# Four cross-attention layers on one core: denominators behind half a projection, the activations' split behind the last maximum, new loads at two layer heads

## The chip, the cores and the metric

One core of a Trainium2 chip runs one program. Its engines work side by side and wait for one another through semaphores: TensorE (PE, with its weight loads as PEld), VectorE (DVE), ScalarE (ACT), GpSimd (POOL) and SyncE (SP), which here issues every DMA. The metric is the device time of one execution in microseconds (us).

## The reference

Four layers follow one another on x of 8 batches x 512 positions x 512 channels; every layer has 16 heads, and its keys and values come from one context of 8 x 512 x 1024:

```
layer 0:       q = x @ Wq (512 -> 1024, heads of 64); k, v = ctx @ Wk, ctx @ Wv
               p = softmax(q k^T / 8 + a bias on up to four key columns)
               x = x + (p v) @ Wo + bo
layers 1 to 3: q = rmsnorm(x) * w @ wq (512 -> 512, 16 heads of 32 on 4 shared
               key/value heads); p = softmax(q k^T / sqrt(32))
               x = x + (p v) @ wo
```

All of it is float32. The kernel holds most operands of its products as a high part, rounded to the matmul's format, and a low rest, and adds three products (high x high, high x low, low x high).

## The kernel before

**Stages.** `project_contexts` makes keys and values of all layers and leaves them in DRAM. Then `attention_layers` is called for layer 0 ("a0": 64-wide heads, two to a tile of 128 channels, so T = 8 tiles) and once for layers 1 to 3 ("a1": T = 4 tiles). Each call has a head that prepares the first tiles and a loop over N iterations, one batch of one layer each (N = 8 in a0, 24 in a1).

**A tile of a0.** PE's order is written out in `head_tile`:

```
1312  for n in range(NS): scores(it, t, n); maxima(it, p + n)
1315  for i in range(NS, M - 2): maxima(it, p + i)
1317  for kt in range(KT): outputs(it, t, kt)
1319  turn(*place(it, t + 1))
1320  denominators(it, t)
1321  free_q(it, t)
1322  project_q(*place(it, t + AHEAD), tiles=range(2))
1323  maxima(it, p + M - 2)
1324  project_q(*place(it, t + AHEAD), tiles=range(2, CK))
1325  maxima(it, p + M - 1)
```

There are NS = 4 blocks of scores (L1170), M = 8 matmuls whose rows DVE reduces to negated maxima for the next tiles (L1146; DVE's `reduce_max`, L995), and 16 matmuls of probabilities by values (L1186). `turn` (L1153) transposes the maxima of the next tile once all 8 are reduced, and ACT copies them into the operands (L881) before the next scores. `denominators` (L1202) wants the sums of probabilities that POOL makes in three adds (L806), each behind one of ACT's exponentials (L915). `project_q` (L1128) makes the queries three tiles ahead, 12 matmuls; half of it is 6.

**DVE in a tile of a0** (`head_tile`, L1068): six maxima, with the normalisation of the tile before (L1016) behind the first; then it waits for ACT's copy of the denominators (L891), and goes on with reciprocals in four parts (L1011), the seventh and eighth maximum between them, and the low part of the next query (`take_q`, L988). In tile t = 5 (`SPLIT_AT`) it also makes the low part of the next batch's activations: `split_x` (L1001) in two halves, behind the maxima i = 1 and i = 4 (`XAT`). ACT makes the high part (L853) just before. `project_q` of the next batch's first tile, which PE comes to at the end of tile 5, needs both halves.

**SP.** In tile t it loads the keys three tiles ahead (L650), in tile 0 of a0 also the next batch's activations into `x_raw` (1 MB, L672), waits for the tile's outputs and loads values (L667), waits for the low part of a query and loads it into the operand rings (L658, six DMAs in a0, twelve in a1).

**The heads.** a0 loads its first keys, its values and both 1 MB chunks of the output weights `wo` (L683, into the buffer of the probabilities), then bias rows and three queries. `round_q` of a query (ACT, L875) waits until the DMAs of the query before have landed. Before the loop ACT rounds both chunks (`round_chunk`, L848) and DVE makes their rests (`rest_chunk`, L965); only then do the first maxima run on DVE. a1 loads batch 0 of a0's result (L675, L672), rounds and splits it, squares it on ACT (L857), adds the four blocks of squares on POOL (L796) and sums them over partitions on PE (L1116, float32); from that come the mean square (L970), its reciprocal (L977) and, through a square root on ACT, the scale that every query needs.

Of the kernel before, what the change touches and what calls it, by code (L numbers as in the profile page):

```python
# [439 lines left out]
def attention_layers(nc, name, kind, x_in, x_out, k_scratch, v_scratch, wq, wo, shared, norm_w=None,  # L440
# [28 lines left out]
    XAT = (1, 4)  # L469
# [14 lines left out]
    LOAD_AT = 2 if has_norm else 0  # L484
# [3 lines left out]
    with ExitStack() as mem:  # L488
# [10 lines left out]
        x_raw = sb("x_raw", [P, CK, S], F32)  # L499
# [137 lines left out]
        def _(sp):  # L637
# [36 lines left out]
            if has_norm:  # L674
                load_x(0)  # L675
                sp.dma_start(nw[:, :], norm_w[0]).then_inc(nw_in, DMA)
                sp.dma_start(w_raw[:, 0, :].rearrange("p (k n) -> p k n", k=CK), chunk(wq[0], 0)).then_inc(w_in[0], DMA)
            else:
                sp.dma_start(bo_cols[:, :], bias["bo"]).then_inc(rows_in, DMA)
                load_k(0, 0)  # L680
                load_v(0)
                for c in range(HALF):
                    sp.dma_start(raw_chunk(HALF + c, c)[0], chunk(wo[0], HALF + c)).then_inc(w_in[c], DMA)  # L683

                def spread(row, n):
                    rows = bias["rows"][row:row + n]
                    return rows.rearrange("r (a s) -> r a s", a=1).broadcast_to((n, RING * H, S))

                q_rows = as_f32(q_ops[:, :, :, PASS - 1, :]).rearrange("p s h n -> p (s h) n")
                k_rows = as_f32(k_ops[:, :, :, PASS - 1, :]).rearrange("p s h n -> p (s h) n")  # L690
                sp.wait_ge(consts_v, 3)
                sp.dma_start(q_rows[BIAS:BIAS + 4], spread(0, 4)).then_inc(rows_set, DMA)
                sp.wait_ge(consts, 3)
                for i in range(2):
                    sp.dma_start(k_rows[BIAS + 2 * i:BIAS + 2 * i + 2], spread(4, 2)).then_inc(rows_set, DMA)
                load_q(0, 0)
                for t in range(1, AHEAD):
                    load_k(0, t)
            if has_norm:
# [3 lines left out]
                sp.wait_ge(x_split, 1)  # L703
                sp.wait_ge(sq_step, 1)
# [4 lines left out]
            for t in range(0 if has_norm else 1, AHEAD):  # L709
                load_q(0, t)  # L710
            with sp.Fori(0, N) as it:
                nxt = (it + 1) % N
                for t in range(T):
# [4 lines left out]
                    if t == LOAD_AT:  # L718


                        sp.wait_ge(x_split, (it + 1 + EARLIER) * XC)
                        for i in range(RES):
                            sp.wait_ge(stored[i], 1 + it * (UR * DMA))
                        load_x((it + 1 + EARLIER) % B)
# [48 lines left out]
        def _(pool):  # L773
# [5 lines left out]
            if not has_norm:  # L779
                pool.sem_inc(x_in_s, DMA)  # L780
                pool.sem_inc(x_hi_done, XC)
                pool.sem_inc(x_split, XC)
# [36 lines left out]
            if has_norm:  # L819
                sum_squares(0)  # L820
# [16 lines left out]
        def _(act):  # L837
# [59 lines left out]
            if has_norm:  # L897
                round_x(0, 0)
# [5 lines left out]
            if not has_norm:  # L904
# [42 lines left out]
        def _(dve):  # L947
# [70 lines left out]
            if has_norm:  # L1018
                split_x(0, 0)
# [6 lines left out]
            if not has_norm:  # L1026
                for c in range(HALF):
                    rest_chunk(HALF + c, c, c + 1)
# [39 lines left out]
            def head_tile(it, t):  # L1068
                p = FIRST[t]
                for i in range(M - 2):  # L1070
# [3 lines left out]
                    if t == SPLIT_AT and i in XAT:  # L1074
                        split_x(it + 1, XAT.index(i))
# [35 lines left out]
        def _(pe):  # L1111
            bank_q = q_taken if has_norm else q_lo

            def sum_squares(n):
                pe.wait_ge(sq_step, (n + 1) * SQ)
                pe.matmul(bank(SUMB), ones[:, :], sq[:, 0, :], start=True, stop=True).then_inc(ssum_done, 1)  # L1116

            def project_q(it, t, tiles=range(CK), first=False, early=False):

                if t == 0 and 0 in tiles and has_norm:  # L1120
                    pe.wait_ge(ms_step, MS * it + 1)
# [94 lines left out]
            if has_norm:  # L1216
                pe.wait_ge(consts, 2)
                pe.wait_ge(consts_v, 4)
                sum_squares(0)
                pe.wait_ge(w_split, 1)  # L1220
            for t in range(AHEAD):
                project_q(0, t, first=(t == 0), early=True)
# [86 lines left out]
            def head_tile(it, t):  # L1309
# [63 lines left out]
def build(nc, a, out):  # L1373
# [4 lines left out]
    with ExitStack() as mem:  # L1378
# [8 lines left out]
        project_contexts(nc, a["ctx_t"], a["wk"], a["wv"], k_scratch, v_scratch, first, bias, bias["rows"])  # L1387
        attention_layers(nc, "a0", Kind(1, INNER0, 64, False), a["x_t"], out, k_scratch, v_scratch,
# [35 lines left out]
```

## Time and profile before

| | |
|---|---|
| median of 3 runs | 4437.71 us (4436.86 to 4444.43) |
| the profiled execution | 4435.94 us, of which the span from first to last instruction is 4434.0 us |
| context projection | 0 to 976.8 us |
| layer 0 (a0), head and 8 iterations | 976.8 to 2214.2 us |
| layers 1 to 3 (a1), head and 24 iterations | 2214.2 to 4434.0 us |
| mean granted clock of PE | 0.983 of full speed |

A page of the profile sums each engine's busy time; a timeline lists instructions in order of time, with the idle time of the engine before them and what ended it in brackets; a table by windows sums a stretch, with the granted clock of PE (PEclk, 1.00 is 2.4 GHz). Much busy time does not say what the end waits for: that is read from who waits for whom in each stage.

### The profile page before, as it was taken

What the parts mean: (1) busy time and instruction counts of PE and PEld (TensorE: products, weight loads), DVE (VectorE), ACT (ScalarE), POOL (GpSimd) and SP (SyncE); (2) the same over time, 40 slices, a digit from 0 to 9 for tenths busy, and PEclk for the clock granted to TensorE, in tenths of its full rate; (3) what the DMA queues carried; (4) which work ended last, traced back from release to release, by engine and by line L of the source; (5) the groups of instructions that cost most, each with busy time, mean ns of one, the idle gap of its engine ahead of it and who ended that gap; (6) DMA issues with size and microseconds to landing.
All of it is one profiled execution on the core that took longest, in us unless ns stands there. A gap on an engine that the chain in (4) does not pass through costs nothing.

```text
span 4434.0 us, 62707 instructions
## 1 busy us (share of the span) xinstructions
PE 4157.8 (94%) x19560; PEld 2635.8 (59%) x19560; DVE 2582.5 (58%) x3586; ACT 2009.9 (45%) x2506; POOL 1842.3 (42%) x924
## 2 busy tenths in 40 slices
PE   9999999987999999999879999999999999999998
PEld 7888888874555555555535555554555544554555
DVE  3122200015556555655577777778777778777777
ACT  2111211114334333433346566656665666656665
POOL 0000000003445444544445566555665555656665
PEclk9999999998999999999979999999999999999999
DMA  5333422234444444444433322332233233322233
GB/s 183 131 128 137 160 85 82 95 108 114 121 124 114 123 122 117 118 124 124 113 83 94 87 72 78 93 105 68 75 88 94 74 85 94 87 85 75 84 88 102
DMA packets 321408, 458.07 MB, mean 103 GB/s; under 512 B 46184, under 2 KB 118888, under 8 KB 321352
## 3 DMA queue, kind: packets, MB, share of 16 engines
q1 hardware_dynamic: 321352, 457.32, 36.6%
q8 instruction: 36, 0.59, 0.1%
q14 instruction: 20, 0.16, 0.0%
HBM read 223.82 MB, written 102.77 MB: 74 GB/s over the span
## 4 chain that ended last, share of the span: by engine, by line
PE 36%; DVE 5%; ACT 5%; issue 4%; SPq 0%; ACTq 0%; DVEq 0%; POOL 0%; DMA 0%
PE a_ps L1186 7%; PE a_ps L1146 7%; PE a_ps L1211 6%; PE a_ps L1128 6%; PE a_ps L1170 6%; ACT a_probs L915 4%; DVE x_lo L1001 2%; PE a_ps L1197 1%; PE a_ps L1202 1%; DVE a_max_cols L995 1%; PE a_ps L1153 1%; PE a_ps L1116 0%; DVE a_qf L985 0%; DVE a_results L1036 0%; DVE wq_lo L962 0%
## 5 line engine op out<-in xcount | busy, mean ns | idle before, releaser
L995 DVE TENSOR_REDUCE a_max_cols<-a_ps 128x1 f32<-128x512 f32 x2086 | 1345.2, 677 | 298.9 <-PE a_ps L1146 294.7
L915 ACT ACTIVATE a_probs<-a_ps 128x1024 f32<-128x1024 f32 x1024 | 1016.5, 1026 | 668.9 <-PE a_ps L1170 653.5
L806 POOL TENSOR_TENSOR a_sums<-a_probs 128x1024 f32<-128x1024 f32 x256 | 606.5, 2384 | 815.9 <-ACT a_probs L915 815.9
L1146 PE MATMUL a_ps<-a_k_ops,a_q_ops 96*128 96x512 f32 x2086 | 822.6, 430 | 58.0 <-DVE a_max_cols L995 28.2
L1011 DVE RECIPROCAL a_stage<-a_stage 128x128 f32<-128x128 f32 x640 | 573.0, 925 | 491.9 <-ACT a_stage L891 491.9
L1170 PE MATMUL a_ps<-a_q_ops,a_k_ops 128*128 128x512 f32 x2560 | 789.6, 410 | 52.9 <-ACT a_probs L915 38.4
L806 POOL TENSOR_TENSOR a_sums<-a_sums,a_probs 128x1024 f32<-128x1024 f32 x320 | 768.4, 2412 | 20.7 <-POOL a_sums L806 12.7
L1186 PE MATMUL a_ps<-a_probs,a_v 128*32 128x512 f32 (+1 forms) x4096 | 662.8, 615 | 33.7 <-ACT a_probs L915 32.1
L1146 PEld LDWEIGHTS a_ps<-a_k_ops,a_q_ops 96*128 96x128 f32 x2086 | 387.9, 191 | 424.0 <-DVE a_max_cols L995 301.6
L1170 PEld LDWEIGHTS a_ps<-a_q_ops,a_k_ops 128*128 128x128 f32 x2560 | 451.4, 190 | 296.5 <-ACT a_probs L915 194.8
L881 ACT ACTIVATE a_q_ops<-a_ps 1x512 fp32r<-1x512 f32 x518 | 304.4, 588 | 296.0 <-PE a_ps L1153 289.5
L783 POOL MEMSET a_ident<- 128x128 f32 x2 | 0.4, 206 | 998.2 <-POOLq L64 976.3
L812 POOL TENSOR_TENSOR a_qn_lo<-a_qf,a_qn_hi 128x512 fp32r<-128x512 f32 x99 | 127.0, 1283 | 665.3 <-ACT a_qn_hi L873 665.3
L303 DVE TENSOR_TENSOR cp_c_lo<-cp_raw,cp_c_hi 128x1024 fp32r<-128x1024 f32 x64 | 78.4, 1225 | 525.1 <-ACT cp_c_hi L247 525.0
L1186 PEld LDWEIGHTS a_ps<-a_probs,a_v 128*32 128x32 f32 (+1 forms) x4096 | 132.3, 117 | 320.4 <-issue 228.3
L1128 PE MATMUL a_ps<-x_hi,wq_hi 128*128 128x512 f32 x664 | 279.1, 420 | 23.7 <-DVE x_lo L1001 18.1
L411 PE MATMUL cp_ps<-cp_w_hi,cp_c_lo 128*128 128x512 f32 (+1 forms) x768 | 284.9, 371 | 0.0
L411 PE MATMUL cp_ps<-cp_w_lo,cp_c_hi 128*128 128x512 f32 (+1 forms) x768 | 284.9, 371 | 0.0
L411 PE MATMUL cp_ps<-cp_w_hi,cp_c_hi 128*128 128x512 f32 (+1 forms) x768 | 284.8, 371 | 0.0
L392 PE MATMUL cp_ps<-cp_c_hi,cp_w_hi 128*128 128x512 f32 x704 | 275.3, 391 | 10.0 <-DVE cp_w_lo L297 9.7
L392 PE MATMUL cp_ps<-cp_c_lo,cp_w_hi 128*128 128x512 f32 x704 | 274.9, 390 | 0.0
L392 PE MATMUL cp_ps<-cp_c_hi,cp_w_lo 128*128 128x512 f32 x704 | 274.8, 390 | 0.0
(87 smaller groups left out, 5180.6 us busy)
## 6 DMA issues: line engine op xcount, KB each, us to landing
a_k_ops<-k_scratch SPq DMA_DIRECT2D x201, 256.0 KB, 3.9
a_q_ops<-a_qn_hi SPq DMA_DIRECT2D x792, 64.0 KB, 2.0
k_scratch<-cp_out SPq DMA_DIRECT2D x88, 512.0 KB, 2.8
a_q_ops<-a_qn_hi SPq DMA_DIRECT2D x268, 128.0 KB, 2.3
cp_raw<-in_ctx_t SPq DMA_DIRECT2D x64, 512.0 KB, 4.0
a_x_raw<-out_t SPq DMA_DIRECT2D x26, 1024.0 KB, 5.4
a_q_ops<-a_qn_lo SPq DMA_DIRECT2D x396, 64.0 KB, 2.0
a_x_res<-out_t SPq DMA_DIRECT2D x96, 256.0 KB, 3.3
```

The lines of the kernel that those rows point to most:

```text
L392: done = pe.matmul(ps[:, m % BANKS, :], w[:, k, n * P:(n + 1) * P], c[par][:, k, :], start=(k == 0 and i == 0), stop=(k == KC - 1 and i == 2))
L411: done = pe.matmul(ps[:, v_bank(n), 0:w], c[par][:, k, t * P:(t + 1) * P], v[:, k, c0:c0 + w], start=(k == 0 and i == 0), stop=(k == KC - ...
L806: pool.tensor_tensor(sums[:, hp], (probs if i == 1 else sums)[:, hp], probs[:, n], ALU.add)\
L881: ins = act.activation(q_ops[SHIFT:SHIFT + 1, t % RING, h, PASS - 1, :], ps[32 * h:32 * h + 1, TURNB, :], ACT.Copy)
L915: act.activation(probs[:, s], ps[:, 2 * (s % 2):2 * (s % 2) + 2, :], ACT.Exp)\
L995: dve.tensor_reduce(max_cols[:, t % 2, col:col + 1], bank(max_bank(p)), AX.X, ALU.max, negate=True).then_inc(reduced, 1)
L1011: dve.reciprocal(stage[:, t % 2, i * n:(i + 1) * n], den[:, i * n:(i + 1) * n])\
L1128: last = pe.matmul(q_bank(t, early), w[:, k, t * P:(t + 1) * P], x[:, k, :], start=(k == 0 and i == 0), stop=(k == CK - 1 and i == 2))
L1146: pe.matmul(bank(max_bank(p)), q_ops[0:SHIFT, s, h, PASS - 1, q * P:(q + 1) * P], k_ops[0:SHIFT, s, k_head(h), PASS - 1, :], start=True, s ...
L1170: last = pe.matmul(bank(2 * (n % 2) + j), k_ops[:, s, k_head(h), p, kt * P:(kt + 1) * P], q_ops[:, s, h, p, :], start=(p == 0), stop=(p == ...
L1186: last = pe.matmul(ps[h * d:(h + 1) * d, OUTB, :], v[:, kt, c0:c0 + d], probs[:, kt * (H // 2) + h // 2, h % 2, :], start=(kt == 0), stop= ...
L1211: last = pe.matmul(bank(OB[o]), w[:, t, o * P:(o + 1) * P], a[:, t, :], start=(t == 0 and i == 0), stop=(t == T - 1 and i == 2))
```

## The change

Five edits, all in `attention_layers`:

1. In a0's `head_tile` PE does the first half of `project_q` before `denominators`, no longer after it.
2. In a0's tile 5 DVE makes both halves of `split_x` after the sixth maximum, no longer after the second and the fifth.
3. a0's output weights are no longer loaded and split in the head. Chunk by chunk they go through `x_raw`, in tiles 1 and 3 of the first iteration: ACT rounds behind the third exponential, DVE makes the rest behind the fifth maximum.
4. `x_raw` is shared by both calls and the activations are loaded in tile 4. The last iteration of a0 loads batch 0 of its own result, so that a1 finds its first activations loaded, rounded and split; a1 drops these steps, drops POOL's sum of the first squares, and sums the four blocks on PE. Its projections no longer wait for the mean square, but for the third in the head, which shares a bank with it.
5. In a0's head the keys, queries and values are loaded in the order of their use.

```diff
-    LOAD_AT = 2 if has_norm else 0
+    LOAD_AT = 2 if has_norm else T - 4
...
-            w_raw = probs[:, 0:4].rearrange("p (a b) c s -> p a (b c s)", a=2)
+            w_raw = x_raw[:, :, :].rearrange("p (a k) s -> p a (k s)", a=1)
...
             if has_norm:
-                load_x(0)
                 sp.dma_start(nw[:, :], norm_w[0]).then_inc(nw_in, DMA)
...
                 load_k(0, 0)
-                load_v(0)
-                for c in range(HALF):
-                    sp.dma_start(raw_chunk(HALF + c, c)[0], chunk(wo[0], HALF + c)).then_inc(w_in[c], DMA)
...
                 load_q(0, 0)
-                for t in range(1, AHEAD):
-                    load_k(0, t)
+                load_k(0, 1)
+                load_q(0, 1)
+                load_v(0)
+                load_k(0, 2)
+                load_q(0, 2)
+                sp.dma_start(raw_chunk(HALF, 0)[0], chunk(wo[0], HALF)).then_inc(w_in[0], DMA)
...
+                            with sp.If(it < N - 1):
+                                sp.wait_ge(w_split, HALF)
+                                x_free()
+                                load_x((it + 1) % B)
+                            with sp.Else():
+                                x_free()
+                                sp.dma_start(x_raw[:, :, :], x_out[0].rearrange("(k p) s -> p k s", p=P))\
+                                    .then_inc(x_in_s, DMA)
...
-                for c in range(HALF):
-                    round_chunk(HALF + c, c, 1)
-                act.wait_ge(w_split, HALF)
             shift(0, 0)
...
+                        if not has_norm and t in WO_AT and s == NS // 2:
+                            with act.If(it == 0):
+                                round_chunk(HALF + WO_AT.index(t), 0, WO_AT.index(t) + 1)
...
-                    if t == SPLIT_AT and i in XAT:
-                        split_x(it + 1, XAT.index(i))
+                    if t in WO_AT and i == M // 2:
+                        with dve.If(it == 0):
+                            rest_chunk(HALF + WO_AT.index(t), 0, WO_AT.index(t) + 1)
+                if t == SPLIT_AT:
+                    for c in range(XC):
+                        split_x(it + 1, c)
...
-                sum_squares(0)
+                sum_squares(0, CK)
...
                 turn(*place(it, t + 1))
-                denominators(it, t)
                 free_q(it, t)
                 project_q(*place(it, t + AHEAD), tiles=range(2))
+                denominators(it, t)
                 maxima(it, p + M - 2)
```

## Rows read from the trace of the kernel before

**Rows 1.** The page's first line.

```profile
span 4434.0 us, 62707 instructions
```

**Rows 2.** By windows, a0: us, busy of PE, PEld, DVE, ACT, POOL; PEclk, DMA, GB/s.

```profile
976.80:2214.20 1237.40, 1110.55 (x4658) 689.30 (x4658) 677.12 (x968) 462.27 (x605) 552.45 (x260) 0.97 0.49 121
```

**Rows 3.** Waits in a0's loop, 1040 to 2210: us in total, times, longest.

```profile
PE a_ps L1202 <- POOL a_sums L806: 67.3, 55, 1.4
```

**Rows 4.** By windows: tiles 0 to 3, 4, 5, 6, 7 of a0's second iteration; tile 4 of the third.

```profile
1181.58:1242.65 61.07, 55.97 (x241) 32.94 (x240) 37.39 (x56) 27.50 (x36) 32.15 (x16) 1.00 0.49 120
1242.65:1262.79 20.14, 15.94 (x63) 8.73 (x64) 14.04 (x16) 8.54 (x11) 12.32 (x6) 0.92 0.47 110
1262.79:1276.87 14.08, 14.01 (x60) 8.15 (x60) 9.28 (x14) 6.88 (x9) 6.06 (x3) 1.00 0.40 101
1276.87:1291.94 15.07, 13.97 (x61) 8.23 (x60) 9.31 (x14) 6.88 (x9) 8.19 (x5) 1.00 0.50 123
1291.94:1329.34 37.40, 35.80 (x156) 26.24 (x156) 12.57 (x18) 7.10 (x9) 9.38 (x6) 1.00 0.47 133
1390.34:1411.68 21.34, 17.21 (x62) 9.02 (x64) 14.04 (x16) 8.54 (x11) 12.24 (x6) 0.84 0.44 103
```

**Rows 5.** Timeline of PE in a plain tile of a0: start, us, what.

```profile
1048.63 0.66 PE L1153 MATMUL a_ps<-a_ident,a_max_cols 128*128 128x128 f32 x4
1050.46 1.08 PE L1202 MATMUL a_ps<-a_sums,a_ones 128*64 128x512 f32 x4 [1.18 <-POOL a_sums L806]
...
1060.19 3.65 PE L1186 MATMUL a_ps<-a_probs,a_v 128*64 128x512 f32 x16
1063.77 0.66 PE L1153 MATMUL a_ps<-a_ident,a_max_cols 128*128 128x128 f32 x4
```

**Rows 6.** Timeline of DVE in the same tile.

```profile
1052.22 1.76 DVE L1011 RECIPROCAL a_stage<-a_stage 128x128 f32<-128x128 f32 x2 [5.86 <-ACT a_stage L891]
...
1058.43 3.11 DVE L995 TENSOR_REDUCE a_max_cols<-a_ps 128x1 f32<-128x512 f32 x5
```

**Rows 7.** Timeline of all engines around `split_x` in the first iteration.

```profile
1104.49 2.38 POOL L806 TENSOR_TENSOR a_sums<-a_probs 128x1024 f32<-128x1024 f32 x1 [7.27 <-ACT a_probs L915]
1104.63 3.33 DVE L1001 TENSOR_TENSOR x_lo<-a_x_raw,x_hi 128x1024 fp32r<-128x1024 f32 x1
...
1107.03 3.13 POOL L806 TENSOR_TENSOR a_sums<-a_sums,a_probs 128x1024 f32<-128x1024 f32 x1 [0.16 <-POOL a_sums L806]
...
1108.62 0.49 PE L1146 MATMUL a_ps<-a_k_ops,a_q_ops 96*128 96x512 f32 x1 [2.49 <-DVE a_max_cols L995]
...
1109.04 5.35 PE L1186 MATMUL a_ps<-a_probs,a_v 128*64 128x512 f32 x16
```

**Rows 8.** Timeline of DVE in a1, `rest_chunk` beside two of POOL's adds.

```profile
2999.28 6.84 DVE L965 TENSOR_TENSOR a_wo_lo<-a_w_raw,a_wo_hi 128x512 fp32r<-128x512 f32 x4
```

**Rows 9.** Timeline of all engines in a0's head.

```profile
1007.02 0.60 ACT L875 ACTIVATE a_qn_hi<-a_ps 128x512 fp32r<-128x512 f32 x1 [8.12 <-DMA a_q_ops<-a_qn_hi]
...
1008.71 1.19 PE L1146 MATMUL a_ps<-a_k_ops,a_q_ops 96*128 96x512 f32 x2 [19.91 <-DVE a_qn_lo L988]
...
1009.72 4.90 DVE L965 TENSOR_TENSOR a_wo_lo<-a_probs,a_wo_hi 128x512 fp32r<-128x512 f32 x8 [1.38 <-ACT a_wo_hi L848]
...
1014.55 0.68 DVE L995 TENSOR_REDUCE a_max_cols<-a_ps 128x1 f32<-128x512 f32 x1
```

**Rows 10.** DMA issues in a0's loop, 1100 to 2212: count, KB, median us to landing.

```profile
a_q_ops<-a_qn_hi SPq DMA_DIRECT2D x240, 128.0 KB, 2.3
...
a_x_raw<-in_x_t SPq DMA_DIRECT2D x7, 1024.0 KB, 7.4
```

**Rows 11.** Timeline of all engines in a1's head.

```profile
2223.80 1.76 DVE L953 MEMSET a_k_ops<- 32x2048 f32 x1 [0.38 <-issue]
...
2229.63 2.04 PE L1116 MATMUL a_ps<-a_sq,a_ones 128*128 128x512 f32 x2 [19.79 <-POOL a_sq L796]
...
2231.94 0.68 DVE L970 TENSOR_SCALAR a_ms<-a_ps 128x512 f32<-128x512 f32 x1
```

More of the change, by code:

```diff
@@ L468, in attention_layers @@
     SUMS = sum(PRE) - len(PRE)
-    XAT = (1, 4)
+    WO_AT = (1, 3)
     PARTS = 4
@@ L498, in attention_layers @@
         x_hi, x_lo = shared["x"]
-        x_raw = sb("x_raw", [P, CK, S], F32)
+        x_raw = shared["x_raw"]
         x_res = sb("x_res", [P, RS, S], F32)
@@ L702, in _ @@
                 load_v(0)
-                sp.wait_ge(x_split, 1)
-                sp.wait_ge(sq_step, 1)
+                sp.wait_ge(sq_step, SQ)
                 load_x(1)
@@ L708, in _ @@
                     .then_inc(w_in[0], DMA)
-            for t in range(0 if has_norm else 1, AHEAD):
-                load_q(0, t)
+                for t in range(AHEAD):
+                    load_q(0, t)
             with sp.Fori(0, N) as it:
@@ L718, in _, with x_free @@
                     if t == LOAD_AT:
[L721 to L724, printed above, removed]
+                        def x_free():
+                            sp.wait_ge(x_split, (it + 1 + EARLIER) * XC)
+                            for i in range(RES):
+                                sp.wait_ge(stored[i], 1 + it * (UR * DMA))
+                        if has_norm:
+                            x_free()
+                            load_x((it + 2) % B)
+                        else:
+                            with sp.If(it < N - 1):
[3 more added lines that the diff above has]
+                            with sp.Else():
+                                x_free()
+                                sp.dma_start(x_raw[:, :, :], x_out[0].rearrange("(k p) s -> p k s", p=P))\
+                                    .then_inc(x_in_s, DMA)
+                    if t == WO_AT[1] - 1 and not has_norm:
+                        with sp.If(it == 0):
+                            sp.wait_ge(w_split, 1)
+                            sp.dma_start(raw_chunk(HALF + 1, 0)[0], chunk(wo[0], HALF + 1)).then_inc(w_in[0], DMA)
                     if t == 0 and has_norm:
@@ L778, in _ @@
             pool.sem_inc(added, CK)
[L779 to L782, printed above, removed]
+            pool.sem_inc(x_in_s, DMA)
+            pool.sem_inc(x_hi_done, XC)
+            pool.sem_inc(x_split, XC)
+            if has_norm:
+                pool.sem_inc(sq_step, CK - 1)
             pool.memset(ident[:, :], 0.0).then_inc(consts, 1)
@@ L897, in _ @@
             if has_norm:
-                round_x(0, 0)
                 squares(0)
@@ L1018, in _ @@
             if has_norm:
-                split_x(0, 0)
                 rest_chunk(0, 0, 1)
@@ L1026, in _ @@
             if not has_norm:
-                for c in range(HALF):
-                    rest_chunk(HALF + c, c, c + 1)
                 dve.wait_ge(rows_in, DMA)
@@ L1112, in _, with sum_squares @@
             bank_q = q_taken if has_norm else q_lo
-            def sum_squares(n):
+            def sum_squares(n, parts=1):
                 pe.wait_ge(sq_step, (n + 1) * SQ)
-                pe.matmul(bank(SUMB), ones[:, :], sq[:, 0, :], start=True, stop=True).then_inc(ssum_done, 1)
+                for k in range(parts):
+                    last = pe.matmul(bank(SUMB), ones[:, :], sq[:, k, :], start=(k == 0), stop=(k == parts - 1))
+                last.then_inc(ssum_done, 1)
             def project_q(it, t, tiles=range(CK), first=False, early=False):
                 if t == 0 and 0 in tiles and has_norm:
-                    pe.wait_ge(ms_step, MS * it + 1)
                     if not first:
@@ L1218, in _ @@
                 pe.wait_ge(consts_v, 4)
-                sum_squares(0)
+                sum_squares(0, CK)
                 pe.wait_ge(w_split, 1)
             for t in range(AHEAD):
+                if has_norm and t == AHEAD - 1:
+                    pe.wait_ge(ms_step, 1)
                 project_q(0, t, first=(t == 0), early=True)
```

3 lines of the change are left out of this document (1 added, 2 removed).

## Prediction

> **What bounds the kernel now.** I read the stages first, then one tile in order of time, then the two places where the change adds work. The profiled execution took 4435.94 us, 1.94 more than its span [rows 1] and 1.77 less than the median 4437.71; the sum is made against it, and what comes out is shifted by +1.77 at the end. In layer 0 PE is busy for 1110.55 of 1237.40 us [rows 2]: 127 us of idle time at most, in the stage that nearly all of the change lies in. The waits seem to name the culprit: the denominators wait 67.3 us, 55 times, for POOL's sums [rows 3]. By tiles, an iteration is 61.07 for tiles 0 to 3, 20.14 from tile 4's turn to tile 5's, then 14.08, 15.07 and 37.40, in all 147.8; in three of the eight iterations the second figure is 21.34, at a granted clock of 0.84 where 1.00 is 2.4 GHz [rows 4].
>
> In a plain tile the turn ends at 1048.63 + 0.66 = 1049.29 and the next at 1064.43: 15.14 us [rows 5]. Denominators start 1.17 later, behind the 1.18 of waiting; DVE's first reciprocal starts 1.76 behind their start (1052.22), 2.93 after the turn, and from there DVE runs without a gap until the last maximum ends at 1061.54 [rows 6]. The outputs start 7.97 behind that reciprocal (1060.19), the next turn ends 12.21 behind it [rows 5, 6]. I found these two distances in all tiles but the one with `split_x` and the one with the output projection. So the loop is closed by denominators, ACT's copy, DVE's stretch, outputs, turn. PE's idle time ahead of the denominators is in this loop, but what ends it only matters by when the denominators start.
>
> **Part by part.** (a) *Half a projection ahead of the denominators.* Six matmuls at 0.23 us apart [rows 5] are 1.4 us: they fill the 1.17 and end 0.2 later. DVE's first reciprocal goes from about 2.98 (mean of the tiles) to 1.40 + 1.76 = 3.16, a plain tile from about 15.2 to 3.16 + 12.21 = 15.37. What PE saves later is not asked for, as DVE's maxima are last. So the 67.3 us vanish as a wait and are worth nothing: +0.4 for tiles 0 to 3, +0.3 for the one after tile 6's turn. Only tile 7, with the output projection, is filled by PE (35.80 of 37.40 [rows 4]): there the wait itself goes, -1.2.
>
> *`split_x` behind the sixth maximum.* Now its first half takes 3.33 us, of which 1.1 are work and the rest is a wait for POOL's add (1104.49, 2.38 long); POOL's next add is stretched to 3.13; PE stands idle for 2.49 and runs its outputs in 5.35 instead of 3.65 [rows 7]. Behind the last maximum none of it stands before the outputs: that tile becomes a plain one, 20.14 to 15.37, -4.77 (-5.97 in the three iterations at 21.34). What is late next: POOL's third add, on which tile 5's denominators wait. The first half of the split gets in between two adds and costs POOL 1.1, so the sums come 2.2 after the turn, not 1.2: 2.2 + 1.76 + 12.21 = 16.2 for 14.08, +2.1. The second half ends about 3.3 after the turn, beside PE's copy chain and ahead of the reciprocals (about 4.0); PE's second half of the next batch's query, which wants it, comes later still. With DVE's second piece also shut out by POOL it is +1.1 more, with no stretch at all +1.0.
>
> Per iteration: +0.4 - 4.77 + 2.1 + 0.3 - 1.2 = -3.1, in three of them -4.3; 5 x -3.1 + 3 x -4.3 = **-28.5**. Tile 0 of the first iteration, whose first reciprocal is earlier today, adds 0.5.
>
> (b) *The output weights in tiles 1 and 3 of the first iteration.* DVE makes four rests of a chunk behind the fifth maximum while POOL is adding. The nearest row is layers 1 to 3, where four such pieces take 6.84 us beside two adds [rows 8], against 4.90 for eight with POOL idle [rows 9]. Pieces and adds exclude each other and alternate. The sixth maximum, and with it outputs and turn, then come 5.6 late, and PE idles long enough to lose about 1.2 as in [rows 4]: 6.8 a tile. Ends: 0.3 to 0.7 if the pieces fall into POOL's pauses, 8.5 if each waits for a whole add and PE's clock stays low as in the split's tile. Nearest is the row of the same operation: **+13.6** for two (range 1 to 17). ACT's four copies stand beside exponentials that have that much time. The loads themselves (1 MB each) lie one to two tiles ahead.
>
> (c) *Layer 0's head.* Queries are rounded behind the landing of the one before: the last of them waits 8.12 us for it, at 1007.02, since those loads stand behind 2 MB of weights; then DVE splits weights for 4.90, 1009.72 to 1014.62, before its first maximum (1014.55) [rows 9]. A query's loads land 2.3 us after issue in the loop [rows 10]. Each of the two steps shortens by up to about 5; issuing a query's six loads takes SP 3.7, so I take 7.6 for both. Without the split the maxima come 4.8 earlier. **-12.4**; ends -4.9 (the split alone) and -13.5.
>
> (d) *The activations' load in tile 4.* 1 MB lands 7.4 us after issue [rows 10]. SP comes to it behind nine loads of tile 4, so it lands some 6.9 us after tile 5's turn; ACT's rounding comes about 7.8 after it. In time: 0. The wait for the free buffer was met tiles before. What the queue has behind it, query loads for three tiles on, has that long.
>
> (e) *Layers 1 to 3's head.* The input is loaded and split already, but PE cannot start the sum before DVE's fills (2223.80 + 1.76 = 2225.56), and one float32 matmul took 2.04 us there; four are 8.2 less overlap, say 7.5, ending near 2233 where the old one ended at 2231.67 and the mean square began at 2231.94 [rows 11]. The projections no longer wait for it, the queries' scale does: **+0.8**; ends -1 and +1.5. Layers 1 to 3 behind their head: order unchanged, 0.
>
> Sum: -28.5 + 0.5 + 13.6 - 12.4 + 0.8 = -26.0, so 4409.9 on the profiled execution and **4412 us** on the median.
>
> **A rule against (b) and the split.** What the rows show is pieces that take turns: 6.84 us for four, with two adds let in [rows 8]. The Trainium skill, page "SBUF — State Buffer", section "SBUF: two separate sides", says that VectorE, reading two SBUF operands, and GpSimd share a port pair as an exclusive lock: whoever starts first holds it for its whole instruction and the other is fully blocked. The trace agrees on the exclusion; the rule says nothing of turns, and by a DVE that holds the pair from piece to piece the wait would fall on POOL.
>
> **Rivals.** *DVE goes first* (0.12): four pieces in one go cost 2.5 us, less what the maxima have to spare: 1.4 for both tiles in place of 13.6, but POOL's third add in tile 5 waits for both halves of the split, +1.1 x 8 = +8.8. -26.0 - 12.2 + 8.8 = -29.4, about 4408. For it: the first half in [rows 7] delays the next add; against: [rows 8].
> *The wait was the bound* (0.05): if DVE's stretch had slack that I do not see, six tiles would lose most of 1.3 in each of 8 iterations, -62, less this forecast's other terms: about 4350. Against: the distances 7.97 and 12.21.
> *Gain eaten* (0.11): weights 8.5 a tile (+3.4 more), the head only -4.9 (+7.5), the split's second half shut out (+8.8): 4412 + 20 = 4432, no change.
> *Activations late* (0.06), the side of slower: ACT's rounding stands in its queue ahead of three exponentials. Some 3 us of lateness are free, since the last exponential is wanted only by the last outputs: landing up to 7.4 + 0.9 + 3 = 11.3 us after issue costs nothing. Beyond it each us is one in seven iterations, with 1.2 for the clock. At 16 us: (4.7 + 1.2) x 7 = 41, 4453; it decides for slower from about 15 us on. For it: the load now shares the DMA engines with nine others, and the head's last query was waited for 8.12 us behind such a transfer [rows 9]; against: a landing of 7.4 in the loop [rows 10].
> That the change does not do what it says is hardly open: PE's and DVE's order is written out.
>
> **The numbers.** The forecast has 0.66, its own range 4398 to 4424: the ends of (b), (c) and (e) added up, -15.5 and +11.6, and drawn in a little below, where all three would have to come together. For 8 in 10, with the gain half eaten and DVE first, I take 4396 to 4430. 0.2% is 8.9 us, about what a measurement of this kernel can tell. Faster: forecast, DVE first, wait was the bound, 0.83; same: 0.11; slower: 0.06.
>
> **What would show it.** The denominators' wait for POOL gone but in tile 5; plain tiles at 15.3 to 15.4, not 14; tile 4's at 15.4 and clock 1.00; tile 5's at 16.2; tiles 1 and 3 of the first iteration near 21 to 22; layer 0's first scores some 12 us earlier after its start. Wrong if plain tiles fall to 14, if the exponentials wait for a rounding that waits for a DMA, or if the third add in tile 5 ends over 3 us after the turn.

## The result and the profile after

The changed kernel takes 4406.02 us (median of 4 runs, 4403.06 to 4408.93), the kernel before in the same comparison 4437.28: a ratio of 0.9928, 95% interval 0.9915 to 0.9942. Forecast were 4412, and 4396 to 4430. So it is faster by 31.3 us, where 25.7 were forecast. The profiled execution took 4408.93 us with a span of 4407.1, so 27.0 less than the one of before.

Two numbers that agree say little about the steps between them. I cut both traces at the same events: layer 0's first scores, its last output product, and the first scores of layers 1 to 3.

| stage | before | after | difference | forecast |
|---|---|---|---|---|
| start to layer 0's first scores | 1022.38 | 1006.14 | -16.2 | -12.4 |
| layer 0, first scores to last output product | 1187.46 | 1171.13 | -16.3 | -14.4 |
| from there to the first scores of layers 1 to 3 | 60.32 | 59.04 | -1.3 | +0.8 |
| from there to the end | 2163.83 | 2170.83 | +7.0 | 0 |
| span | 4434.0 | 4407.1 | -26.9 | -26.0 |

The forecast of layer 0 is the sum of (a), its 0.5 and (b). In these two profiles the total came out within 1 us because three stages gained 8 us more than forecast and the last lost 7: that is luck.

**The loop.** By windows: tiles 0 to 3 of layer 0's second iteration, then its next four stretches, and the two stretches after tile 4's turn in the third iteration (the answers to [rows 4]).

```profile
1176.94:1238.34 61.40, 60.08 (x242) 32.14 (x241) 37.15 (x56) 28.01 (x36) 33.47 (x16) 1.00 0.47 113
1238.34:1253.76 15.42, 14.74 (x60) 7.79 (x59) 12.10 (x16) 8.67 (x11) 7.13 (x5) 1.00 0.68 189
1253.76:1269.99 16.23, 15.34 (x61) 8.30 (x62) 12.56 (x15) 7.00 (x9) 11.40 (x5) 1.00 0.47 111
1269.99:1285.27 15.28, 14.99 (x61) 8.03 (x61) 9.29 (x14) 7.00 (x9) 8.34 (x5) 1.00 0.51 120
1285.27:1321.45 36.18, 35.75 (x158) 26.14 (x157) 12.57 (x18) 7.11 (x9) 8.41 (x6) 1.00 0.43 119
1382.86:1398.16 15.30, 14.99 (x61) 8.03 (x61) 12.23 (x16) 8.66 (x11) 8.03 (x5) 1.00 0.73 188
1398.16:1413.48 15.32, 15.01 (x61) 8.03 (x61) 11.65 (x15) 7.00 (x9) 10.49 (x5) 1.00 0.52 124
```

The tile with the split fell from 20.14 to 15.42, and its clock stays at 1.00. The one behind it rose from 14.08 to 16.23 in this iteration, but only to 15.32 in the third. Tiles 0 to 3 became 0.3 longer, tile 7 1.2 shorter. A plain tile in PE's timeline (the answer to [rows 5]) and the start of DVE's stretch in it:

```profile
1191.80 0.66 PE L1169 MATMUL a_ps<-a_ident,a_max_cols 128*128 128x128 f32 x4
1193.78 1.08 PE L1218 MATMUL a_ps<-a_sums,a_ones 128*64 128x512 f32 x4
...
1195.53 1.77 DVE L1025 RECIPROCAL a_stage<-a_stage 128x128 f32<-128x128 f32 x2 [6.00 <-ACT a_stage L907]
...
1203.51 3.65 PE L1202 MATMUL a_ps<-a_probs,a_v 128*64 128x512 f32 x16
1207.09 0.66 PE L1169 MATMUL a_ps<-a_ident,a_max_cols 128*128 128x128 f32 x4
```

The denominators wait for nothing; DVE's reciprocals start 3.07 behind the turn's end, the outputs 7.98 behind those, and the tile takes 15.29. Of the 67.3 us of waiting [rows 3] PE keeps 3.5 in six tiles, as the waits in the loop show:

```profile
PE a_ps L1218 <- POOL a_sums L824: 3.5, 6, 0.6
```

**The output weights.** Timeline of DVE and PE in tile 1 of the first iteration:

```profile
1030.77 6.35 DVE L979 TENSOR_TENSOR a_wo_lo<-x_raw,a_wo_hi 128x512 fp32r<-128x512 f32 x4 [0.39 <-ACT a_wo_hi L864]
...
1037.78 1.11 PE L1169 MATMUL a_ps<-a_ident,a_max_cols 128*128 128x128 f32 x4 [4.46 <-DVE a_max_cols L1009]
...
1041.38 1.92 PE L1218 MATMUL a_ps<-a_sums,a_ones 128*64 128x512 f32 x4
```

Four pieces take 6.35, close to the 6.84 of [rows 8]; PE waits 4.46 for the sixth maximum, and the denominators that follow take 1.92 instead of 1.08, at half clock (granted: 0.50 from 1038.9 to 1041.4, and 0.76 in the 3.6 us behind). The four stretches that answer to the first row of the windows above take 20.37, 17.31, 20.29 and 17.29 in this iteration, from the end of one turn to the end of the next, 75.3; less the 61.4 of that row it is 13.9 for both chunks.

**Layer 0's head.** Timeline of all engines: the three roundings of queries, the first maximum, the first scores (the answers to [rows 9]).

```profile
981.77 0.60 ACT L891 ACTIVATE a_qn_hi<-a_ps 128x512 fp32r<-128x512 f32 x1 [8.66 <-PE a_ps L1144]
988.88 0.60 ACT L891 ACTIVATE a_qn_hi<-a_ps 128x512 fp32r<-128x512 f32 x1 [6.51 <-DMA a_q_ops<-a_qn_hi]
995.80 0.60 ACT L891 ACTIVATE a_qn_hi<-a_ps 128x512 fp32r<-128x512 f32 x1 [6.32 <-DMA a_q_ops<-a_qn_hi]
...
998.36 1.29 DVE L1009 TENSOR_REDUCE a_max_cols<-a_ps 128x1 f32<-128x512 f32 x2 [1.24 <-PE a_ps L1162]
...
1006.14 2.07 PE L1186 MATMUL a_ps<-a_q_ops,a_k_ops 128*128 128x512 f32 x4 [0.50 <-ACT a_q_ops L897]
```

The first two roundings in the kernel before:

```profile
983.11 0.60 ACT L875 ACTIVATE a_qn_hi<-a_ps 128x512 fp32r<-128x512 f32 x1 [8.65 <-PE a_ps L1128]
998.30 0.60 ACT L875 ACTIVATE a_qn_hi<-a_ps 128x512 fp32r<-128x512 f32 x1 [14.60 <-DMA a_q_ops<-a_qn_hi]
```

The third rounding comes 11.2 earlier than the 1007.02 of before, and the first maximum 2.56 behind it instead of 7.53. Of the 11.2, 1.3 were there at the first rounding, which waits for PE: the last matmul of the context projection ended at 972.59 instead of 973.93, and the change does not touch that stage. So 9.9 belong to the two steps between the queries, 1.3 to chance, and 5.0 to the weights' rests.

**The activations.** Timeline of ACT: the first rounding of the next activations in the second and in the third iteration.

```profile
1245.67 1.06 ACT L869 ACTIVATE x_hi<-x_raw 128x1024 fp32r<-128x1024 f32 x1 [0.89 <-DMA x_raw<-in_x_t]
...
1389.17 1.05 ACT L869 ACTIVATE x_hi<-x_raw 128x1024 fp32r<-128x1024 f32 x1
```

In the second iteration it waits for the load, in the third not. By iteration, counted from the end of the turn that opens tile 5's attention (the prediction's part (d) and the expectations call it tile 5's turn; the stretch that it opens is the 20.14 of [rows 4]):

| iteration | rounding starts | this stretch | the next |
|---|---|---|---|
| 2 | 7.33 | 15.42 | 16.23 |
| 3 | 6.32 | 15.30 | 15.32 |
| 4 | 6.32 | 15.30 | 15.33 |
| 5 | 7.64 | 15.74 | 16.22 |
| 6 | 6.89 | 15.30 | 15.91 |
| 7 | 7.87 | 15.96 | 16.22 |
| 8 | 7.61 | 15.68 | 16.24 |

The two lengths follow when the load lands. That was in no step of the forecast, and it is the first thing that the experiments had to settle.

**Layers 1 to 3.** In the loop of these layers tile 1 lasts 18.95 us, from its first scores to the next tile's, in most iterations of both profiles, and 20.2 to 21.8 in five iterations of after that have no extra work. Timeline of all engines in one of these five, and then in an ordinary one:

```profile
2628.48 4.29 DVE L1015 TENSOR_TENSOR x_lo<-x_raw,x_hi 128x2048 fp32r<-128x2048 f32 x1
2629.31 1.31 POOL L834 TENSOR_TENSOR a_a_lo<-a_stage,a_a_hi 128x512 fp32r<-128x512 f32 x1
2632.92 0.47 PE L1144 MATMUL a_ps<-x_hi,wq_hi 128*128 128x512 f32 x1 [1.82 <-DVE x_lo L1015]
...
2720.08 3.04 DVE L1015 TENSOR_TENSOR x_lo<-x_raw,x_hi 128x2048 fp32r<-128x2048 f32 x1
2720.91 3.37 POOL L834 TENSOR_TENSOR a_a_lo<-a_stage,a_a_hi 128x512 fp32r<-128x512 f32 x1
2723.27 0.47 PE L1144 MATMUL a_ps<-x_hi,wq_hi 128*128 128x512 f32 x1 [0.59 <-DVE x_lo L1015]
```

DVE's split and POOL's next operation both wait for the end of POOL's add. Where POOL comes first, its operation takes 1.31 and the split 4.29; where DVE does, 3.37 and 3.04. In both cases DVE had been waiting for 0.8 us when POOL's operation came up. DVE's delay is on PE's way: PE idles 1.82 instead of 0.59, and then runs at a lower clock, as the windows of the first case show (0.84 and 0.64 granted). Below, a race is called lost where the split takes 4.29.

```profile
2631.00:2635.00 4.00, 2.18 (x8) 1.70 (x8) 4.00 (x4) 3.81 (x6) 0.00 (x0) 0.84 0.00 0
2635.00:2638.00 3.00, 3.00 (x10) 2.38 (x9) 0.73 (x2) 0.01 (x1) 0.00 (x0) 0.64 0.00 0
```

### The profile page after: what moved, and what is told of

It is laid out like the page before. It is cut to its first block, busy times and chain, and to the rows that moved or that the text cites. A ratio compares the mean times of both kernels' runs of the same rounds, so it can differ in the third digit from the quotient of the medians.

```text
span 4407.1 us, 62744 instructions
## 1 busy us (share of the span) xinstructions
PE 4202.3 (95%) x19566; PEld 2623.9 (60%) x19566; DVE 2600.0 (59%) x3585; ACT 2016.3 (46%) x2505; POOL 1837.8 (42%) x921
## 4 chain that ended last, share of the span: by engine, by line
PE 34%; DVE 6%; ACT 5%; issue 5%; ACTq 0%; SPq 0%; DVEq 0%; POOL 0%; DMA 0%
PE a_ps L1202 7%; PE a_ps L1162 7%; PE a_ps L1227 6%; PE a_ps L1186 6%; PE a_ps L1144 5%; ACT a_probs L926 4%; DVE x_lo L1015 2%; PE a_ps L1213 1%; DVE a_max_cols L1009 1%; PE a_ps L1218 1%; DVE a_stage L1025 1%; PE a_ps L1169 1%; PE a_ps L1132 1%; DVE a_qf L999 0%; DVE a_results L1047 0%
## 5 line engine op out<-in xcount | busy, mean ns | idle before, releaser
L1162 PE MATMUL a_ps<-a_k_ops,a_q_ops 96*128 96x512 f32 x2086 | 860.7, 443 | 40.9 <-DVE a_qf L999 11.3
L1202 PE MATMUL a_ps<-a_probs,a_v 128*32 128x512 f32 (+1 forms) x4096 | 645.6, 606 | 33.4 <-ACT a_probs L926 31.9
L834 POOL TENSOR_TENSOR a_a_lo<-a_stage,a_a_hi 128x512 fp32r<-128x512 f32 x160 | 247.0, 1544 | 72.1 <-ACT a_a_hi L911 72.1
```

The lines of the kernel that those rows point to most:

```text
L1162: pe.matmul(bank(max_bank(p)), q_ops[0:SHIFT, s, h, PASS - 1, q * P:(q + 1) * P], k_ops[0:SHIFT, s, k_head(h), PASS - 1, :], start=True, s ...
L1202: last = pe.matmul(ps[h * d:(h + 1) * d, OUTB, :], v[:, kt, c0:c0 + d], probs[:, kt * (H // 2) + h // 2, h % 2, :], start=(kt == 0), stop= ...
```

## The experiments

All times of stages are from the profiles. The kernel before had a median of 4448.8, 4446.3 and 4448.2 us beside the three groups of runs that follow, so ratios and stages are compared, not microseconds of different groups. A stage is read from one execution, and that one can lie some 12 us off its kernel's median. "Layer 0's loop" is the second row of the table above; the unedited kernel is the changed one.

**The change once more.**

> The changed kernel once more, unedited, as the base for the three others. Theory (layers 1 to 3 are untouched behind their head; the 6.9 us that they took longer in the profile of after, 2170.8 against 2163.8 from their first scores to the end, are half-clock stretches that fall differently from execution to execution): here these layers take anything from 2164 to 2171. Rival (the change itself costs layers 1 to 3 some 7 us): 2170 to 2172 again, with the same iterations lengthened.

4410.35 us, ratio 0.9907 (0.9883 to 0.9931). Layers 1 to 3 took 2166.8 from their first scores on, with no lost race. Over all the profiles but the last one below, in which nothing touches this loop, they took 2160.1 to 2183.9, and the number of lost races goes from 0 to 10: none in five profiles at 2160.1 to 2166.8, one at 2165.5, four at 2165.1, five at 2170.8, six at 2168.8, nine at 2176.9, ten at 2183.9. Iterations with the weights' work in the same tile vary as well (24.1 to 26.6 in that tile), so that even without a lost race 2166.8 occurs. The profile of before had one and took 2163.8. So the 7 us lie within what these layers vary by, and nothing here puts them down to the change.

**PE's order undone.**

```diff
                 turn(*place(it, t + 1))
+                denominators(it, t)
                 free_q(it, t)
                 project_q(*place(it, t + AHEAD), tiles=range(2))
-                denominators(it, t)
                 maxima(it, p + M - 2)
```

> PE's old order in layer 0: denominators ahead of the first half of the projection, all else as after. Theory (the loop is closed by DVE's stretch, so the wait was worth nothing in plain tiles): plain tiles 15.1 to 15.25 instead of 15.29, worth -4 in all, and tile 7, which PE fills, 37.4 instead of 36.2, worth +9: the whole 4 to 6 us slower than after, with some 60 us of waiting for POOL back. Rival (the wait was the bound): plain tiles near 16.5, 50 to 60 us slower.

4436.01 us, ratio 0.9968 (0.9956 to 0.9981). Layer 0's loop: 1188.8, which is 18.5 more than the unedited kernel's 1170.3 in the same group. Neither theory: plain tiles went to 15.1 to 15.27 and tile 7 to 37.4 to 37.7, as forecast, but the stretch behind the split became 17.5 in six of eight iterations instead of 16.2. Of the 18.5, tile 7 makes 11.6 and this stretch 8.5. Windows of that stretch in the second iteration, and PE in it:

```profile
1254.78:1272.28 17.50, 15.29 (x60) 8.91 (x60) 12.92 (x15) 6.88 (x9) 10.01 (x5) 0.90 0.42 98
```

```profile
1256.99 1.76 PE L1218 MATMUL a_ps<-a_sums,a_ones 128*64 128x512 f32 x4 [2.21 <-POOL a_sums L824]
1258.68 0.79 PE L1144 MATMUL a_ps<-x_hi,wq_hi 128*128 128x512 f32 x1
```

With the late split POOL's sums come 2.2 behind the turn, in all eight iterations; PE idles for all of that, and denominators and projection then run at a lower clock (1.76 instead of 1.08, 0.58 granted). In the other two iterations the gap is the same 2.2, but the clock stays at 1.00 and the stretch takes 16.2: the 1.3 us are the clock's. In the changed kernel half a projection stands in that gap.

**The order alone**, in the kernel before (the same lines, the other way).

> The kernel of before with the first edit alone: half a projection ahead of the denominators in layer 0. Theory (the wait is on no path in plain tiles; only tile 7 is filled by PE): plain tiles 15.3 instead of 15.1 to 15.25, tile 7 36.2 instead of 37.4, tile 5's split as before at 20 to 21.5: layer 0 from its first scores to its last output product 4 to 7 us shorter than before's 1187.5, so much less than the 18.5 by which undoing the same edit lengthened the changed kernel, since without the late split there is no gap ahead of tile 5's denominators to fill. Rival (the edit is worth 18 us by itself): 1167 to 1171.

4430.86 us in one run. Layer 0's loop 1178.3, 9.2 less than before's 1187.5: half of the 18.5, but more than the 4 to 7 expected. Windows of the four stretches behind tile 4's turn, second iteration, first and last:

```profile
1241.21:1260.01 18.80, 16.63 (x62) 8.40 (x61) 12.65 (x16) 8.66 (x11) 11.27 (x6) 0.91 0.48 119
...
1290.60:1326.49 35.89, 35.75 (x158) 26.15 (x157) 12.61 (x18) 7.11 (x9) 8.43 (x6) 1.00 0.51 145
```

Tile 7 gained as forecast. What I had not foreseen is the tile with the split at 18.8 instead of 20.14: the first half now starts 1.5 into POOL's add, not at its beginning, and takes 1.95 instead of the 3.33 of [rows 7]. Timeline of ACT in this tile, first in before, then here:

```profile
1248.24 0.60 ACT L875 ACTIVATE a_qn_hi<-a_ps 128x512 fp32r<-128x512 f32 x1 [2.59 <-PE a_ps L1128]
1250.33 1.05 ACT L853 ACTIVATE x_hi<-a_x_raw 128x1024 fp32r<-128x1024 f32 x1
...
1245.45 0.60 ACT L875 ACTIVATE a_qn_hi<-a_ps 128x512 fp32r<-128x512 f32 x1 [1.20 <-PE a_ps L1128]
1247.54 1.05 ACT L853 ACTIVATE x_hi<-a_x_raw 128x1024 fp32r<-128x1024 f32 x1
```

The turn ends at 1242.66 in before and at 1241.22 here. With the wait for the sums no longer ahead of it, the projection is done earlier; ACT, which rounds that query ahead of its exponentials, comes to the activations 6.32 behind the turn instead of 7.67, and POOL's adds move with the exponentials. So the edit moves ACT's and POOL's work in this tile forward by 1.3.

**The split back in the middle.**

```diff
-                if t == SPLIT_AT:
-                    for c in range(XC):
-                        split_x(it + 1, c)
+                    if t == SPLIT_AT and i in (1, 4):
+                        split_x(it + 1, (1, 4).index(i))
```

> The activations' split back behind the second and the fifth maximum of tile 5, all else as after. Theory (the split held the outputs and PE's clock): tile 4's turn to tile 5's 20.1 to 21.5 instead of 15.5, the next one 14.1 to 15 instead of 15.9: 24 to 32 us slower than after. Rival (the gain in layer 0 came from the order of PE): at most 5 us slower.

4443.95 us, ratio 0.9989 (0.9976 to 1.0001): nearly the whole gain is gone. Layer 0's loop 1198.2, 27.9 more than unedited; the tile with the split takes 19.5 to 21.2 in seven iterations, the next 15.3. (In the eighth DVE's first half got in ahead of POOL's add and took 1.21; there the two are 16.4 and 16.8.) PE's timeline shows the wait of [rows 7] back to the hundredth:

```profile
1253.50 0.79 PE L1161 MATMUL a_ps<-a_k_ops,a_q_ops 96*128 96x512 f32 x1 [2.49 <-DVE a_max_cols L1009]
```

**The weights' rests behind the last maximum.**

```diff
-                    if t in WO_AT and i == M // 2:
-                        with dve.If(it == 0):
-                            rest_chunk(HALF + WO_AT.index(t), 0, WO_AT.index(t) + 1)
+                if t in WO_AT:
+                    with dve.If(it == 0):
+                        rest_chunk(HALF + WO_AT.index(t), 0, WO_AT.index(t) + 1)
                 if t == SPLIT_AT:
```

> The rests of the output weights behind the sixth maximum of tiles 1 and 3, as the split, no longer behind the fifth; all else as after. Theory (in after they hold the sixth maximum 5.0 and cost 2.0 of half clock in the following tile, twice: 13.9): they fit between the last maximum and the reciprocals, tiles of 15.3 to 16.3, 12 to 14 us faster than after. Rival (the conflict with POOL only moves: POOL's third add and with it the denominators come 3 us late in both tiles): 6 to 8 us faster.

4402.07 us, ratio 0.9878 (0.9851 to 0.9904). Layer 0's loop 1157.6, 12.7 less than unedited; the four stretches take 15.51, 15.37, 15.28 and 15.37. Timeline of tile 1:

```profile
1030.60 6.26 DVE L979 TENSOR_TENSOR a_wo_lo<-x_raw,a_wo_hi 128x512 fp32r<-128x512 f32 x4
...
1034.93 1.08 PE L1218 MATMUL a_ps<-a_sums,a_ones 128*64 128x512 f32 x4
...
1036.78 1.75 DVE L1025 RECIPROCAL a_stage<-a_stage 128x128 f32<-128x128 f32 x2
```

The pieces take as long as before, but they end as the reciprocals would have begun. (The medians, 4410.35 and 4402.07, differ by 8 only. The profiled execution is the longest of four, 4409.45, and has ten lost races in layers 1 to 3.)

**The activations earlier**, in tile 2 for all iterations but the first:

```diff
+                            with sp.If(it == 0):
+                                sp.wait_ge(w_split, HALF)
+                                x_free()
+                                load_x((it + 1) % B)
+                    if t == 2 and not has_norm:
...
+                        with sp.If(it > 0):
                             with sp.If(it < N - 1):
-                                sp.wait_ge(w_split, HALF)
                                 x_free()
                                 load_x((it + 1) % B)
```

> The activations of iterations 1 to 7 loaded in tile 2 instead of tile 4 (iteration 0, where the buffer holds output weights until then, as after). Theory (in after the load lands 6.2 to 7.8 us behind tile 5's turn and ACT wants it at 6.3: what is later delays the exponentials, POOL's third add, and from 7.2 on the outputs): tile 5 and the tile behind it 15.3 and 15.3 in every iteration from the second on, layer 0 some 5 to 8 us shorter than after's 1171.1 from its first scores to its last output product. Rival (the 16.2 comes from DVE's split and POOL's adds shutting each other out, as the prediction had it): 16.2 stays, no gain.

4391.68 us in one run; layer 0's loop 1163.6, 7.5 less than after's, and 2.7 to 7.6 less than in the four profiles with the same layer 0 loop (1166.3 to 1171.2). From the second iteration on the two stretches take 15.27 to 15.29 and 15.31 to 15.34, without exception. DVE's split and POOL's adds are those of after's third and fourth iteration; the 16.2 came from the load.

**And later**, in tile 5 (`LOAD_AT = T - 3`):

> The activations loaded one tile later, in tile 5. They land some 22 us behind tile 5's turn. Theory (no slack beyond 7.2 us): tile 5 takes 15 to 18 us more, in eight iterations layer 0 is 120 to 145 us longer. Prediction's rival as it was priced (3 us more of slack): some 95 longer. If the load were hidden by something else: under 20 longer.

4547.24 us; layer 0's loop 1302.1, 131 more. The stretch takes 31.9 to 32.8 in seven iterations and 34.5 in the first. Waits in the loop:

```profile
ACT x_hi L869 <- DMA x_raw<-in_x_t: 111.4, 7, 17.5
ACT x_hi L869 <- DMA x_raw<-out_t: 16.1, 1, 16.1
```

127.5 us of waiting make 131 of loss: lateness passes on in full, without the 3 us of slack.

**The head's old order of loads**, with half of the weights:

```diff
                 load_k(0, 0)
+                load_v(0)
+                sp.dma_start(raw_chunk(HALF, 0)[0], chunk(wo[0], HALF)).then_inc(w_in[0], DMA)
...
-                load_v(0)
                 load_k(0, 2)
                 load_q(0, 2)
-                sp.dma_start(raw_chunk(HALF, 0)[0], chunk(wo[0], HALF)).then_inc(w_in[0], DMA)
```

> In layer 0's head the values and the first 1 MB of output weights are loaded ahead of the queries again (before had 2 MB there), everything else as after. Theory (the queries' small loads stood behind the weights' packets): the step from the first to the second rounding of a query 10 to 13 us instead of 7.1, first scores at 1009 to 1012 instead of 1006 to 1008. Rival (the six key loads that SP issued between the queries were what cost): the step stays within 1.5 us of 7.1.

4405.63 us in one run. First scores at 1012.12, against 1006.1 to 1008.0 in the two profiles of the unedited kernel. Timeline of ACT:

```profile
981.71 0.60 ACT L891 ACTIVATE a_qn_hi<-a_ps 128x512 fp32r<-128x512 f32 x1 [7.77 <-PE a_ps L1144]
994.93 0.60 ACT L891 ACTIVATE a_qn_hi<-a_ps 128x512 fp32r<-128x512 f32 x1 [12.63 <-DMA a_q_ops<-a_qn_hi]
1001.78 0.60 ACT L891 ACTIVATE a_qn_hi<-a_ps 128x512 fp32r<-128x512 f32 x1 [6.26 <-DMA a_q_ops<-a_qn_hi]
```

The first step is 13.2, where it is 7.1 to 8.9 in the profiles with the changed kernel's head, and the second 6.85, where it is 6.9 to 7.3. The key loads between the queries are those of after, so it is the transfers ahead, and they cost the first step only. I had written the expectation for weights and values together; which of the two weighs how much was not tried.

**The head of layers 1 to 3.**

```diff
-                pe.wait_ge(consts_v, 4)
+                pe.wait_ge(consts_v, 2)
                 sum_squares(0, CK)
...
+            else:
+                pe.wait_ge(consts_v, 4)
             pe.wait_ge(bank_q, AHEAD)
```

> In the head of layers 1 to 3 PE waits for the ones alone before it sums the squares, and for DVE's fills of the operand rings only ahead of the first maxima; else as after. Theory (in after the sum waits 8 us for the fills and the mean square then waits for the sum): the sum starts some 8 us earlier, the mean square is held only by DVE's own fills and weight rests, 3 us earlier: 56 us instead of 59 from layer 0's last output product to the first scores. Rival (the queries' loads close the head, not the mean square): still 59.

4399.36 us in one run; 56.25 from layer 0's last output product to the first scores, against 59.04 and 60.06. Now the mean square follows DVE's weight rests without a gap, where in after it waited 2.94 for the sum; here, and then in after:

```profile
2193.32 2.74 DVE L976 SCALAR_TENSOR_TENSOR wq_lo<-a_w_raw,a_nw,wq_hi 128x512 fp32r<-128x512 f32 x4
2195.97 0.68 DVE L984 TENSOR_SCALAR a_ms<-a_ps 128x512 f32<-128x512 f32 x1
...
2198.60 0.69 DVE L984 TENSOR_SCALAR a_ms<-a_ps 128x512 f32<-128x512 f32 x1 [2.94 <-PE a_ps L1132]
```

**Three of these together**: rests behind the last maximum, the earlier load, the head of layers 1 to 3.

> After with three edits together: rests of the output weights behind the sixth maximum, activations loaded in tile 2 from the second iteration on, and PE's wait for DVE's fills in the head of layers 1 to 3 put behind the sum of squares. If the three gains add up: layer 0 1151 instead of 1171.1, head of layers 1 to 3 56.3 instead of 59.0; with 2160 to 2184 for the rest, spans of 4374 to 4398. If they share a cause (late activations and late sums in the first iteration): layer 0 at 1155 or more.

4385.84 us, ratio 0.9871 (0.9849 to 0.9894). Layer 0's loop 1151.7, the head 56.1, the rest 2165.1 with four lost races. The gains add up, to within 2 us.

**And the split of layers 1 to 3 in halves.**

```diff
-    XT = CK if has_norm else CK // 2
+    XT = CK // 2
...
                     if t == SPLIT_AT and i == main - 1:
                         split_x(it + 1, 0)
+                        split_x(it + 1, 1)
```

(and two calls of `round_x` behind the last exponential).

> The same with the activations of layers 1 to 3 rounded and split in two halves there too, still behind the last maximum of tile 1. Theory (tile 1 of these layers is lengthened, 20.2 to 21.8 instead of 18.95, exactly where DVE's split loses a race with POOL and takes 4.3 instead of 3.0, so that PE idles 1.8 ahead of the projection and its clock falls): with a half ready earlier PE idles no more than 0.6 in any iteration and tile 1 is 18.4 to 19.0 in all plain iterations, the layers 2150 to 2162 from first scores to end. Rival (the half clock comes from elsewhere, or two pieces meet POOL twice): tiles of 20 to 22 as often as without the edit, and no shorter.

4372.96 us, ratio 0.9832 (0.9817 to 0.9848), and five runs within 4370.98 to 4373.35, where the kernel before spread over 4436.72 to 4457.72. Layers 1 to 3 take 2155.9; tile 1 is 18.69 to 18.71 in 18 iterations, and longer only in the first and where weights change. Timeline of DVE and PE in a plain one, and its window (clock 1.00):

```profile
2606.66 4.11 DVE L1029 TENSOR_TENSOR x_lo<-x_raw,x_hi 128x1024 fp32r<-128x1024 f32 x2
...
2608.92 0.47 PE L1159 MATMUL a_ps<-x_hi,wq_hi 128*128 128x512 f32 x1
...
2610.82 0.50 PE L1159 MATMUL a_ps<-x_hi,wq_hi 128*128 128x512 f32 x1 [0.27 <-DVE x_lo L1029]
```

```profile
2597.00:2616.00 19.00, 17.41 (x93) 8.14 (x91) 15.10 (x20) 16.92 (x21) 13.18 (x7) 1.00 0.21 52
```

Both halves together take 4.11, no less than a lost race, but PE starts on the first of them and waits 0.27 for the second. Against an undisturbed tile nothing is gained, as the tile behind takes 18.9 instead of 18.6; the lost races are gone, and tile 1 takes 23.0 instead of 24.1 to 26.6 where weights change. This is the fastest version; its profile's span is 4371.6 us, 62 below before's.

## Why the prediction was right, and where it was not

*(a), the order of PE: right for plain tiles and tile 7, wrong for what it is worth.* The loop is closed by DVE, the 67.3 us were no loss: 15.37 forecast, 15.29 measured, and tile 7 lost its 1.2. But the sum gave the edit +0.4 + 0.3 - 1.2 an iteration, 4 us in all, and undoing it costs 18.5. (The terms of the sum add up to -29.0, not -28.5; that is half a us.) The step that failed is "What PE saves later is not asked for": it looked at DVE and at time alone. A gap in PE's work is also paid for by the clock of what follows, and this edit fills the gap that stands there with the late split (2.21 of idle time, then 0.90 granted in six iterations of eight). And ACT does ask for what PE saves: the query that it rounds ahead of its exponentials is ready 1.3 earlier (order_only).

*(a), the split behind the sixth maximum: right.* -4.77 to -5.97 forecast for that tile, -4.5 to -6.0 measured; moving it back cost 27.9.

*(a), the stretch behind it: right number, by luck.* I had POOL's third add at 2.2 behind the turn, because the split's first half gets in between, and 16.2 for the stretch. Both numbers appeared, 2.18 and 16.2, but only where the activations were late; in time it is 1.30 and 15.3. The split does stretch the third add (3.16 for 2.39), but I had added that to the old order of PE, in which ACT's exponentials come 1.3 later: with the old order and the late split (den_first) the sums end 2.1 to 2.2 behind the turn in all iterations, though in seven of them ACT did not wait for the load. The new order brings the sums forward, and a late load puts them back. An agreement to a tenth proved nothing about the mechanism.

*(b), the weights' rests: right.* 13.6 forecast, 13.9 measured, with 5.0 for the wait where I had 5.6 and 2.0 for the clock where I had 1.2.

*(c), layer 0's head: the size was off.* "Each of the two steps shortens by up to about 5 ... I take 7.6 for both": the first shortened by 8.1 (15.19 to 7.11), the second by 1.8. The weights' rests were 5.0 for 4.8. With the 1.3 of chance -16.2 in all, and -14.9 without it, beyond the end of -13.5. I had spread one delay over two steps; the 2 MB stood ahead of the first query's loads, and that step paid for most of it.

*(d), the activations' load: wrong.* The forecast was "in time: 0", with 3 us free behind it. The rounding was taken at 7.8 behind the turn, from a tile of before, where it is 7.6 to 7.7; the first edit itself moves it to 6.3 (order_only), and the load lands between 6.2 and 7.8. In den_first, with the old order, ACT comes to it at 7.6 to 7.8 in seven iterations, and there the load has landed. The load's lateness costs 7.5 us, and one tile later it is 131, not the some 95 that the rival's pricing would give. So the slower rival named a mechanism that is at work, at its edge: it did not decide, because the load is late by 1.6 at most.

*(e), the head of layers 1 to 3: +0.8 forecast, -1.3 measured, just beyond the end of -1* (59.0 to 60.1 in the eight profiles with this head, so -0.3 to -1.3). The four float32 sums took 5.58, not 7.5:

```profile
2192.98 5.58 PE L1132 MATMUL a_ps<-a_sq,a_ones 128*128 128x512 f32 x8 [15.71 <-DVE a_k_ops L967]
```

*Layers 1 to 3: 0 forecast, +7.0 in the profile*, within what these layers vary by.

*The rivals.* "DVE goes first" fell: the rests took 6.35. The Trainium skill's page "SBUF — State Buffer", section "SBUF: two separate sides", has the one who starts first hold the shared ports for its whole instruction. The trace agrees in the race of layers 1 to 3 (1.31 and 4.29, or 3.37 and 3.04); it shows besides that the next in line is not always the same engine, nor always the one that has waited longer. "The wait was the bound" fell with plain tiles of 15.29. "Gain eaten" fell in each of its terms: the weights cost 7.0 a tile, not 8.5, the head gave 16.2, not 4.9, and POOL's third add ended 1.3 to 2.2 behind the turn, not 3.3.

## What to carry to other kernels

Price an idle gap twice: by the time itself, where something waits for its end, and by the clock of the work behind it; an edit that saves no time where it stands may fill the gap that another edit opens. Ask of every engine, not only of the one that closes the loop, whether it waits for what the gap delays: here ACT did. When work is moved to a place where a tile has become shorter, take its due time from the new tile, not from the old one, and look at when its transfers land in every iteration. Put DVE work that meets POOL behind the last result that PE waits for, and hand it over in halves: then a lost race is hidden.

## What the runs showed that was not expected

Layers 1 to 3 differ by up to 24 us between profiles of kernels that have the same loop there (2160.1 to 2183.9). The larger part is a race between DVE and POOL that moves a single operation by 1.25 us: with PE's clock it lengthens the tile by 1.2 to 2.9, and the ten lost races of the longest profile make 20 us. What tips the race was not found. Nor was it found why the same gap of 2.2 us ahead of the same work lowered the clock in six iterations of den_first and left it at 1.00 in two. A 1 MB load in layer 0's loop landed 6.5 to 8.2 us after its issue at the same place of the program, and five of these seven landings were late for ACT.
